# CIN recommender kernel on one core: the maps summed by VectorE straight from the accumulators, and event 4 of a tile turned into a split step

## The chip, the cores and the metric

One NeuronCore of a Trainium2 chip runs the whole program. The metric is the device time of one execution in microseconds (us), the median of several runs. The engines are TensorE (PE, with its weight loads as PEld), VectorE (DVE), ScalarE (ACT), GpSimd (POOL) and SyncE (SP), which only issues DMA here.

## The reference, cut to what matters

For 1024 samples, 39 embedding rows of 16 numbers are looked up (e). Two layers of a compressed interaction network follow, and a small tower of three matrix products:

```python
z0 = einsum('bid,bjd->bdij', x0, x0).reshape(B, D, 39*39)
cur0 = relu(einsum('bdk,kl->bld', z0, W0))            # 128 maps
next_h, direct0 = split(cur0, 2, axis=1)              # 64 and 64
z1 = einsum('bid,bjd->bdij', x0, next_h).reshape(B, D, 39*64)
cur1 = relu(einsum('bdk,kl->bld', z1, W1))            # 128 maps
result = concatenate([direct0, cur1], axis=1)
z = sum(result, axis=-1)                              # over the 16 dims
h = relu(concatenate([z, dense_ctx]) @ W_top1 + b_top1)
y = relu(h @ W_top2 + b_top2) @ W_top3
```

The changed part is how `sum(relu(...), axis=-1)` is formed for direct0 and for cur1, and in which precision path one chunk of the layer-1 product goes through TensorE.

## The kernel before, in words

**Tiles.** The batch is cut into 8 blocks of 128 samples. A block has 4 tiles, each of 4 of the 16 dims by 128 samples (512 columns). There are 32 tiles. Layer 0 of a tile accumulates in one PSUM bank, `acc[tile % 2]`, and layer 1 of the same tile in that same bank after it.

**Events.** The work of a tile is a string of events, `TILE_EVENTS = "FVR0F0FV0HTVWFF"` (line 59); the first two tiles use `FIRST_EVENTS`. Event 4 is the fifth letter. Letters:

- `F`: two chunks of layer 1 in plain fp32: two matmuls, each recorded as two, on `products` (`native`, L940).
- `V` and `W`: two chunks of layer 1 as a *split step*: ACT rounds the products to fp32r (`round_high`, L782, into `zh`), another engine takes the rest (`low1`, into `zl`), and TensorE does four fp32r matmuls on the high half (L982) and two on the low half (L989). For `V` the low half is made by POOL (L525), for `W` by VectorE (L636).
- `H`, `K`: the chunk left over, half plain and half split.
- `0`, `R`: layer 0 of the *next* tile. TensorE selects pairs of fields into a PSUM slot (`fill`, L922), ACT squares them twice, first into `zh` (L776) and then in place (L777), VectorE takes the low half (`low0`, L622; for `R` `low_rest`, L628), and TensorE does L950 and L957 (for `R` L966).
- `T`: transposes the embeddings of a tile two ahead (L915; VectorE's part is `split_x`, L604). `M`, `N`, `Y`: the tower, added to tiles 1 and 2 of a block.

**Order by leads.** Each engine walks the same list of events, in slots `e`. In slot `e` it does, in the order of its `slots_of`, what belongs to an event some slots ahead or behind. TensorE does event `e` itself, the low half of a `0` three slots late (`LAG0`), that of a `V` or `W` two late (`LAG1`), and last the `fill` of the event three ahead. ACT squares for event `e + 2`, and after that rounds for event `e + 3`. VectorE first takes low halves of `R`, `K`, `W` at `e + 1`, then multiplies for layer 1 at `e + 4` (`multiply`, L614), then takes the low half of a `0` at `e`, then `split_x`, `lay_out` and `sums`. POOL takes low halves of `V` and `H` at `e + 2`, and issues the gathers of the embedding tables in its free slots (L516). All engines wait by semaphores, each runs its own list strictly in order.

**Slots in PSUM.** There are two slots (`SLOTS = 2`). A `fill` may only start when the event two back among the users of slots was read: the fill for event 8 of a tile (a `0`) waits until VectorE has done `low0` of event 3.

**Maps.** ACT applies the relu: L798 for direct0 (64 rows), L805 for cur1 (128 rows), into `maps`, which keeps all 16 dims of a block. VectorE sums over the dims with reductions, two of 12 dims (L651) and a last one (L659) for each of the two kinds in a block, in slots given by `DIRECT_PARTS` and the like. `cur_ready` lets TensorE open layer 0 of the tile after next in that bank (at the `R` event), `direct_ready` lets it open layer 1 (at event 0 of the next tile).

The slots of ACT and of TensorE, in their core:

```python
            def slots_of(e, i):                     # ACT
                ...
                if kind_of(e + ACT_LEAD) in tuple(LAYER0):
                    square(e + ACT_LEAD, i)
                ...
                if kind_of(e + ROUND_LEAD) in ("V", "W"):
                    round_high(e + ROUND_LEAD, i)
```

Of the kernel before, what the change touches and what calls it, by code (L numbers as in the profile page):

```python
# [38 lines left out]
OWN = FULL0 - 1  # L39
PART = DIM - DT  # L40

# [16 lines left out]

TILE_EVENTS = "FVR0F0FV0HTVWFF"
FIRST_EVENTS = "FFR0F0FF0FKTWFF"  # L60
# [10 lines left out]
SLOTS = 2  # L71
NSPLIT = 9
NLOW = 8
NPROD = 10
# [15 lines left out]

DIRECT_PARTS, DIRECT_LAST = [(1, 14), (1, 15)], (2, 14)
CUR_PARTS, CUR_LAST = [(3, 6), (3, 13)], (0, 6)

# [121 lines left out]
def build(nc, ids, tables, places_in, small_in, counts_in, sel_in, fold_in, w0a_in, w0b_in, w1_in, dense_in, top1_in, b1_in, top2_in, b2_in,  # L215
# [59 lines left out]
    with ExitStack() as ctx:  # L275
        def sb(name, shape, dt=F32):
            return ctx.enter_context(nc.sbuf_tensor(name, shape, dt))

        def sem(name):
            return ctx.enter_context(nc.semaphore(name))  # L280
# [6 lines left out]
        xsel = sb("xsel", [KR, XSEL, COLS], F32R)  # L287
        maps = sb("maps", [P, 2, DIM + 1, P])
        products = sb("products", [P, NPROD, WIDE])
# [86 lines left out]
        cur_ready = sem("cur_ready")  # L376
        direct_part = sem("direct_part")
        cur_part = sem("cur_part")
        direct_feats = sem("direct_feats")
# [65 lines left out]
        def dims_of(which, tile):  # L445

            q = tile % QUARTERS
            at = q * DT + (q == QUARTERS - 1)
            return maps[:, which, at:at + DT, :].rearrange("p d b -> p (d b)")

# [124 lines left out]
        def _(dve):  # L575
# [70 lines left out]

            def sum_part(which, lo, n, b, i, ready, part):

                dve.wait_ge(ready, QUARTERS * b + QUARTERS - 1 + i * QUARTERS)
                dims = maps[lo:P, which, :, n * NEXT:n * NEXT + NEXT]  # L650
                dve.tensor_reduce(dims[:, PART, :], dims[:, 0:PART, :].rearrange("p d b -> p b d"), AX.X,  # L651
                                  ALU.add).then_inc(part, 1)

            def sum_last(which, feat, lo, b, i, ready, part, feats):
                dve.wait_ge(ready, QUARTERS * (b + 1) + i * QUARTERS)
                dve.wait_ge(part, 2 * (b + 1) + i * 2)
                if b > 0:
                    dve.wait_ge(filled, through("fills", first["M", b - 1], i))
                dve.tensor_reduce(feat[lo:P, :], maps[lo:P, which, PART:].rearrange("p d b -> p b d"), AX.X,  # L659
                                  ALU.add).then_inc(feats, 1)  # L660

# [18 lines left out]
            def sums(e, i):  # L680

                b, q, at = tile_slot(e)
                if (q, at) in DIRECT_PARTS:
                    sum_part(0, NEXT, DIRECT_PARTS.index((q, at)), b, i, direct_ready, direct_part)
                if (q, at) == DIRECT_LAST:
                    sum_last(0, feat_d, NEXT, b, i, direct_ready, direct_part, direct_feats)
                if (q, at) in CUR_PARTS:
                    sum_part(1, 0, CUR_PARTS.index((q, at)), b, i, cur_ready, cur_part)
                if (q, at) == CUR_LAST and b > 0:
                    sum_last(1, feat_c, 0, b - 1, i, cur_ready, cur_part, cur_feats)  # L690

# [67 lines left out]
        def _(act):  # L759
# [29 lines left out]
            def relu0(tile, i):  # L789
                a = acc[tile % 2]  # L790
                wait_split(act, last["0", tile], i)
                if tile >= 2:
                    act.wait_ge(multiplied, through("steps1", last["1", tile - 2], i))
                act.activation(hid[0:NEXT, tile % 2, :], a[0:NEXT], ACT.Relu)
                act.activation(hid[NEXT:P, tile % 2, :], a[0:NEXT], ACT.Relu).then_inc(hid_ready, 1)  # L795
                if tile >= QUARTERS and tile % QUARTERS == 0:
                    act.wait_ge(direct_feats, tile // QUARTERS + i)
                act.activation(dims_of(0, tile)[NEXT:P], a[NEXT:P], ACT.Relu).then_inc(direct_ready, 1)  # L798

            def relu1(tile, i):  # L800
                wait_split(act, split_of[tile], i)
                act.wait_ge(native_done, through("native", last["1", tile], i))
                if tile >= QUARTERS and tile % QUARTERS == 0:
                    act.wait_ge(cur_feats, tile // QUARTERS + i)
                act.activation(dims_of(1, tile), acc[tile % 2], ACT.Relu).then_inc(cur_ready, 1)  # L805

# [22 lines left out]
            def slots_of(e, i):  # L829
# [275 lines left out]
```

## Time and profile before

| what | us |
|---|---|
| median of 3 runs (786.3 to 790.1) | 786.35 |
| the profiled execution, its own time | 787.32 |
| its span in the trace | 785.5 |
| TensorE busy | 767.6 (98%) |
| VectorE busy | 681.4 (87%) |
| ScalarE busy | 483.4 (62%) |
| GpSimd busy | 551.6 (70%) |
| mean granted TensorE clock | 0.996 |

A busy time is the union of an engine's instructions. Matmul records overlap, since they are pipelined and their ends are modelled: what one costs is read from one start to the next, or from the chain of waits, not from its length.

### The profile page before, as it was taken

Reading aid. Unit: us, or ns where it says so; the run is one execution under the profiler, and the core shown is the slowest. Engines: PE = TensorE matmul, PEld = TensorE weight load, DVE = VectorE, ACT = ScalarE, POOL = GpSimd, SP = SyncE. Lnnn points to the kernel's source line nnn. Section 1 sums busy time; section 2 is a strip of 40 time slices with the busy share of each in tenths; the row PEclk is TensorE's granted clock in tenths of the full one; section 3 lists DMA queues with packets and bytes.
Section 4 is the critical chain, followed back from the end, with each engine's and each line's share of the span. In section 5 each row is a group of like instructions: output and inputs, shape, how many; then the busy total and the mean of one; then the engine's idle time right before and its main releaser. Section 6 shows DMA issues by size and latency. Waiting matters only on the chain.

```text
span 785.5 us, 10568 instructions
## 1 busy us (share of the span) xinstructions
PE 767.6 (98%) x2970; PEld 509.8 (65%) x2970; DVE 681.4 (87%) x638; ACT 483.4 (62%) x669; POOL 551.6 (70%) x416
## 2 busy tenths in 40 slices
PE   6889999999999999999999999999999999999997
PEld 6855566666666666666666666667666666666664
DVE  6677899979898899988999798988999889997984
ACT  2454566766666666666567666666666666676642
POOL 6677278888788778888788887887788873343341
PEclk9989999999999999999999999999999999999999
DMA  8399999998989799997999989998999989999891
GB/s 281 88 210 223 242 251 249 240 241 233 261 214 248 186 233 241 251 265 192 246 247 251 239 192 268 232 247 195 262 253 246 222 207 256 231 244 227 217 253 28
DMA packets 70608, 178.96 MB, mean 228 GB/s; under 512 B 22392, under 2 KB 27468, under 8 KB 70325
## 3 DMA queue, kind: packets, MB, share of 16 engines
q1 hardware_dynamic: 61237, 176.22, 89.1%
q0 software_dynamic: 9344, 2.41, 2.9%
q8 instruction: 13, 0.21, 0.1%
q14 instruction: 14, 0.11, 0.1%
HBM read 175.92 MB, written 2.63 MB: 227 GB/s over the span
## 4 chain that ended last, share of the span: by engine, by line
PE 94%; DVE 1%; POOL 1%; ACT 1%; DMA 1%; issue 1%; SPq 0%; ACTq 0%; POOLq 0%
PE psum L940 39%; PE psum L982 14%; PE psum L950 11%; PE psum L989 7%; PE psum L922 6%; PE psum L957 6%; PE psum L896 2%; PE psum L904 2%; PE psum L915 2%; PE psum L996 1%; PE psum L1028 1%; PE psum L966 1%; PE psum L973 1%; DMA products<-small_dram 1%; PE psum L974 1%; POOL rows L516 1%
## 5 line engine op out<-in xcount | busy, mean ns | idle before, releaser
L614 DVE TENSOR_TENSOR products<-products,psum 128x1024 f32<-128x1024 f32 x320 | 380.3, 1213 | 23.3 <-ACT psum L795 15.2
L516 POOL DMA_INDIRECT rows<-tbl_dram,ids_now x292 | 298.5, 1022 | 80.4 <-issue 66.9
L940 PE MATMUL psum<-products,w 128*128 128x512 f32 x728 | 343.7, 594 | 2.4 <-DVE products L614 2.4
L525 POOL TENSOR_TENSOR zl<-products,zh 128x1024 fp32r<-128x1024 f32 x90 | 214.3, 2381 | 118.9 <-ACT zh L782 118.1
L940 PEld LDWEIGHTS psum<-products,w 128*128 128x128 f32 x728 | 137.6, 189 | 111.4 <-issue 94.2
L776 ACT ACTIVATE zh<-psum 128x1024 fp32r<-128x1024 f32 (+1 forms) x128 | 117.3, 917 | 106.9 <-PE psum L922 106.8
L782 ACT CAST zh<-products 128x1024 fp32r<-128x1024 f32 x122 | 124.6, 1045 | 70.8 <-DVE products L614 70.8
L622 DVE TENSOR_TENSOR zl<-psum,zh 128x1024 fp32r<-128x1024 f32 x96 | 116.9, 1218 | 15.7 <-ACT psum L777 15.6
L777 ACT ACTIVATE psum<-psum 128x1024 f32<-128x1024 f32 (+1 forms) x128 | 116.2, 908 | 0.8
L982 PE MATMUL psum<-zh,w1h 128*128 128x512 f32 x244 | 108.2, 443 | 0.0
L922 PE MATMUL psum<-xsel,sel 104*128 104x512 f32 (+1 forms) x224 | 98.6, 510 | 2.2 <-DVE zl L622 1.4
L982 PE MATMUL psum<-zh,w1l 128*128 128x512 f32 x244 | 95.9, 393 | 0.0
L950 PE MATMUL psum<-zh,w0h 128*128 128x512 f32 x192 | 88.6, 461 | 0.0
L989 PE MATMUL psum<-zl,w1h 128*128 128x512 f32 x244 | 85.2, 435 | 0.0
L950 PE MATMUL psum<-zh,w0l 128*128 128x512 f32 x192 | 75.7, 394 | 0.0
L957 PE MATMUL psum<-zl,w0h 128*128 128x512 f32 x192 | 71.1, 453 | 0.0
L636 DVE TENSOR_TENSOR zl<-products,zh 128x1024 fp32r<-128x1024 f32 x32 | 62.6, 1955 | 0.4 <-ACT zh L782 0.3
L922 PEld LDWEIGHTS psum<-xsel,sel 104*128 104x128 f32 (+1 forms) x224 | 41.3, 185 | 31.7 <-issue 23.1
L989 PEld LDWEIGHTS psum<-zl,w1h 128*128 128x128 f32 x244 | 45.9, 189 | 21.0 <-issue 12.0
L982 PEld LDWEIGHTS psum<-zh,w1l 128*128 128x128 f32 x244 | 45.9, 188 | 16.5 <-issue 7.4
L982 PEld LDWEIGHTS psum<-zh,w1h 128*128 128x128 f32 x244 | 45.9, 188 | 16.5 <-issue 7.4
L628 DVE TENSOR_TENSOR zh<-psum,zh 12x512 fp32r<-12x512 f32 x32 | 22.1, 689 | 36.1 <-ACT psum L777 35.9
(78 smaller groups left out, 645.7 us busy)
## 6 DMA issues: line engine op xcount, KB each, us to landing
products<-x_dram SPq DMA_DIRECT2D x320, 256.0 KB, 6.6
products<-x_dram SPq DMA_DIRECT2D x640, 128.0 KB, 7.0
rows<-tbl_dram,ids_now POOLq DMA_INDIRECT x292
x_dram<-xrows SPq DMA_DIRECT2D x32, 80.0 KB
products<-small_dram SPq DMA_DIRECT2D x1, 1600.0 KB, 6.9
w<-w_dram SPq DMA_DIRECT2D x1, 1280.0 KB, 12.7
top<-top_dram SPq DMA_DIRECT2D x2, 512.0 KB
products<-w0a_dram SPq DMA_DIRECT2D x1, 448.0 KB, 7.5
```

Source lines behind the costliest of these rows:

```text
L516: pool.indirect_dma_start(rows[:, f * DIM:(f + 1) * DIM], None, tables[f], bass.IndirectOffsetOnAxis(ap=ids_now[:, f:f + 1], axis=0)).then ...
L525: pool.tensor_tensor(zl[:, lo(e), :], products[:, prod(e), :], zh[:, half(e), :].bitcast(F32), ALU.subtract).then_inc(low_p, 1)
L614: dve.tensor_tensor(to, to, hid[:, tile % 2:tile % 2 + 1, :].to_broadcast([P, PAIR, COLS]), ALU.mult).then_inc(multiplied, 1)
L622: dve.tensor_tensor(zl[:, lo(e), :], slot_of(e).rearrange("p a b -> p (a b)"), zh[:, half(e), :].bitcast(F32), ALU.subtract).then_inc(low_ ...
L776: act.activation(zh[0:r, half(e), 0:n * COLS], src, ACT.Square).then_inc(high0_ready, 1)
L782: act.copy(zh[:, half(e), :], products[:, prod(e), :]).then_inc(rounded, 1)
L922: ins = pe.matmul(to[0:r, n, :], sel[:, c + n, 0:r], xsel[:, tile % XSEL, :], start=True, stop=True)
L940: ins = pe.matmul(acc[tile % 2], w1[:, c + n, :], products[:, prod(e), n * COLS:(n + 1) * COLS], start=(opens(e) and n == 0), stop=(closes ...
L950: pe.matmul(acc[tile % 2], w[:, c + n, :], zh[:, half(e), n * COLS:(n + 1) * COLS], start=False, stop=False)
L957: ins = pe.matmul(acc[tile % 2], w0h[:, c + n, :], zl[:, lo(e), n * COLS:(n + 1) * COLS], start=False, stop=(closes(e) and n == PAIR - 1))
L982: pe.matmul(acc[tile % 2], w[:, split_chunks.index(c), n, :], zh[:, half(e), n * COLS:(n + 1) * COLS], start=False, stop=False)
L989: ins = pe.matmul(acc[tile % 2], w1h[:, split_chunks.index(c), n, :], zl[:, lo(e), n * COLS:(n + 1) * COLS], start=False, stop=(low_closes ...
```

## The change

VectorE now applies the relu and adds over the quarters of a block in one instruction from the accumulator (`add_relu`), 64 rows for direct0 and 128 rows for cur1, once each a tile; after the fourth quarter it adds the 4 remaining dims in two steps (`over_dims`). ACT's L798 and L805 and VectorE's four kinds of reductions go. `maps` keeps 4 + 2 dims in place of 17. Event 4 of `TILE_EVENTS` turns from `F` into `W` (tiles 2 to 31), with one buffer more for `zh` and for `zl`.

```diff
-TILE_EVENTS = "FVR0F0FV0HTVWFF"
+TILE_EVENTS = "FVR0W0FV0HTVWFF"
-NSPLIT = 9
-NLOW = 8
+NSPLIT = 10
+NLOW = 9
-DIRECT_PARTS, DIRECT_LAST = [(1, 14), (1, 15)], (2, 14)
-CUR_PARTS, CUR_LAST = [(3, 6), (3, 13)], (0, 6)
+DIRECT_LAG = RELU_LAG + 1
+CUR_LAG = 1
-        maps = sb("maps", [P, 2, DIM + 1, P])
+        maps = sb("maps", [P, 2, DT + DT // 2, P])
-            def sum_part(which, lo, n, b, i, ready, part):
...
-            def sum_last(which, feat, lo, b, i, ready, part, feats):
...
+            def add_relu(which, lo, tile, i, ready):
+                sums = maps[lo:P, which, 0:DT, :].rearrange("p d b -> p (d b)")
+                if tile % QUARTERS == 0:
+                    dve.tensor_scalar(sums, acc[tile % 2][lo:P], 0.0, None, ALU.max).then_inc(ready, 1)
+                else:
+                    dve.wait_ge(ready, tile + i * QUARTERS)
+                    dve.scalar_tensor_tensor(sums, acc[tile % 2][lo:P], 0.0, sums, ALU.max,
+                                             ALU.add).then_inc(ready, 1)
+            def over_dims(which, feat, lo, b, i, ready, pairs_ready, feats):
                 dve.wait_ge(ready, QUARTERS * (b + 1) + i * QUARTERS)
+                pairs = maps[lo:P, which, DT:DT + DT // 2, :]
+                dve.tensor_tensor(pairs, maps[lo:P, which, 0:DT // 2, :], maps[lo:P, which, DT // 2:DT, :],
+                                  ALU.add).then_inc(pairs_ready, 1)
+                dve.wait_ge(pairs_ready, b + 1 + i)
                 if b > 0:
                     dve.wait_ge(filled, through("fills", first["M", b - 1], i))
+                dve.tensor_tensor(feat[lo:P, :], pairs[:, 0, :], pairs[:, 1, :], ALU.add).then_inc(feats, 1)
             def sums(e, i):
+                for tile in range(TILES):
+                    if last["0", tile] + DIRECT_LAG == e:
+                        wait_split(dve, last["0", tile], i)
+                        dve.wait_ge(hid_ready, tile + 1 + i * QUARTERS)
+                        add_relu(0, NEXT, tile, i, direct_ready)
...
+                    if last["1", tile] + CUR_LAG == e:
+                        wait_split(dve, split_of[tile], i)
+                        dve.wait_ge(native_done, through("native", last["1", tile], i))
+                        add_relu(1, 0, tile, i, cur_ready)
...
-                act.activation(dims_of(0, tile)[NEXT:P], a[NEXT:P], ACT.Relu).then_inc(direct_ready, 1)
-
-            def relu1(tile, i):
...
-                act.activation(dims_of(1, tile), acc[tile % 2], ACT.Relu).then_inc(cur_ready, 1)
...
-                for tile in range(TILES):
-                    if last["1", tile] + 1 == e:
-                        relu1(tile, i)
```

**Where the instructions stand.** The same place of the program, the passage from tile 2 to tile 3 (events 0 to 5 of tile 3), on three engines. Line numbers are each kernel's own.

VectorE before. `products` is a multiply, `zl<-psum` the low half of a `0`, `zh<-psum` that of the `R`:

```order
L614 TENSOR_TENSOR products<-products,psum 128x1024 [waits spread2]
L628 TENSOR_TENSOR zh<-psum,zh 12x512 [waits squared]
L614 TENSOR_TENSOR products<-products,psum 128x1024 [waits spread3]
L614 TENSOR_TENSOR products<-products,psum 128x1024 [waits spread4]
L622 TENSOR_TENSOR zl<-psum,zh 128x1024 [waits squared,split0_done]
L614 TENSOR_TENSOR products<-products,psum 128x1024 [waits spread5]
```

VectorE in the changed kernel:

```order
L608 TENSOR_TENSOR products<-products,psum 128x1024 [waits spread2]
L648 SCALAR_TENSOR_TENSOR maps<-psum,maps 128x512 [waits cur_ready,native_done,split1_done]
L622 TENSOR_TENSOR zh<-psum,zh 12x512 [waits squared]
L608 TENSOR_TENSOR products<-products,psum 128x1024 [waits spread3]
L630 TENSOR_TENSOR zl<-products,zh 128x1024 [waits rounded,split1_done]
L608 TENSOR_TENSOR products<-products,psum 128x1024 [waits spread4]
L616 TENSOR_TENSOR zl<-psum,zh 128x1024 [waits squared,split0_done]
L608 TENSOR_TENSOR products<-products,psum 128x1024 [waits spread5]
```

Two instructions are new: the sum of cur1 ahead of the `R`'s low half, and the low half of event 4 (`zl<-products,zh`), which stands behind the multiply of event 6 and ahead of the multiply of event 7 and of the low half of event 3.

ScalarE before, from the squares of the `R` on. The two ACTIVATE of a pair are the squares of one event, CAST is a rounding:

```order
L776 ACTIVATE zh<-psum 76x512 [waits split0_done,filled]
L777 ACTIVATE psum<-psum 76x512
L805 ACTIVATE maps<-psum 128x512 [waits native_done,split1_done]
L776 ACTIVATE zh<-psum 128x1024 [waits split0_done,filled]
L777 ACTIVATE psum<-psum 128x1024
L776 ACTIVATE zh<-psum 128x1024 [waits split0_done,filled]
L777 ACTIVATE psum<-psum 128x1024
L782 CAST zh<-products 128x1024 [waits split1_done,multiplied]
```

ScalarE in the changed kernel:

```order
L778 ACTIVATE zh<-psum 76x512 [waits split0_done,filled]
L779 ACTIVATE psum<-psum 76x512
L778 ACTIVATE zh<-psum 128x1024 [waits split0_done,filled]
L779 ACTIVATE psum<-psum 128x1024
L784 CAST zh<-products 128x1024 [waits split1_done,multiplied]
L778 ACTIVATE zh<-psum 128x1024 [waits split0_done,filled]
L779 ACTIVATE psum<-psum 128x1024
L784 CAST zh<-products 128x1024 [waits split1_done,multiplied]
```

The relu of cur1 is gone, and the rounding of event 4 stands between the squares of event 3 and those of event 5.

TensorE in the changed kernel, from event 4 to the low halves of events 3 and 4. In the kernel before, two rows `L940` stand in place of the first four, and the last two are absent:

```order
L971 MATMUL psum<-zh,w1h 128x512 [waits rounded]
L971 MATMUL psum<-zh,w1l 128x512
L971 MATMUL psum<-zh,w1h 128x512
L971 MATMUL psum<-zh,w1l 128x512
L939 MATMUL psum<-zh,w0h 128x512 [waits high0_ready]
L939 MATMUL psum<-zh,w0l 128x512
L939 MATMUL psum<-zh,w0h 128x512
L939 MATMUL psum<-zh,w0l 128x512
L911 MATMUL psum<-xsel,sel 128x512 [waits low_v]
L911 MATMUL psum<-xsel,sel 128x512
L946 MATMUL psum<-zl,w0h 128x512 [waits low_v]
L978 MATMUL psum<-zl,w1h 128x512 [waits low_w]
```

The fill of event 8 (`psum<-xsel,sel`) stands between the high half of event 4 and its low half.

## Rows read from the trace of the kernel before

**Rows 1.** The page: busy time, share of the span and instructions of each engine.

```profile
PE 767.6 (98%) x2970; PEld 509.8 (65%) x2970; DVE 681.4 (87%) x638; ACT 483.4 (62%) x669; POOL 551.6 (70%) x416
```

**Rows 2.** Waits: engine, line waited for: us in total, times, longest us.

```profile
PE psum L940 <- DVE products L614: 2.4, 1, 2.4
PE psum L922 <- DVE zl L622: 1.4, 1, 1.4
```

**Rows 3.** The chain of waits in one tile, 436 to 446 us: start, us, what.

```profile
438.54 0.93 PE psum L982 x4
...
440.17 0.47 PE psum L989 x2
...
441.55 1.72 PE psum L940 x4
```

**Rows 4.** Timeline of ACT in that tile: start, us, engine, line, operation.

```profile
439.58 1.02 ACT L777 ACTIVATE psum<-psum 128x1024 f32<-128x1024 f32 x1
440.52 1.02 ACT L776 ACTIVATE zh<-psum 128x1024 fp32r<-128x1024 f32 x1
442.37 1.04 ACT L782 CAST zh<-products 128x1024 fp32r<-128x1024 f32 x1
```

**Rows 5.** Timeline of VectorE: the `R` of the tile before, then that tile.

```profile
415.80 0.69 DVE L628 TENSOR_TENSOR zh<-psum,zh 12x512 fp32r<-12x512 f32 x1 [0.97 <-ACT psum L777]
...
437.70 0.69 DVE L628 TENSOR_TENSOR zh<-psum,zh 12x512 fp32r<-12x512 f32 x1 [2.32 <-ACT psum L777]
438.42 2.35 DVE L614 TENSOR_TENSOR products<-products,psum 128x1024 f32<-128x1024 f32 x2
440.69 1.22 DVE L622 TENSOR_TENSOR zl<-psum,zh 128x1024 fp32r<-128x1024 f32 x1
```

**Rows 6.** Timeline of TensorE in that tile, from the end of event 5's matmuls.

```profile
443.80 0.40 PE L950 MATMUL psum<-zh,w0l 128*128 128x512 f32 x1
444.04 0.63 PE L922 MATMUL psum<-xsel,sel 104*128 104x512 f32 x2
```

**Rows 7.** VectorE's low half of a `W` beside gathers alone, and behind POOL's own.

```profile
64.58 1.23 DVE L636 TENSOR_TENSOR zl<-products,zh 128x1024 fp32r<-128x1024 f32 x1 [0.26 <-ACT zh L782]
65.49 1.13 POOL L516 DMA_INDIRECT rows<-tbl_dram,ids_now  x1 [0.30 <-issue]
...
748.54 2.38 POOL L525 TENSOR_TENSOR zl<-products,zh 128x1024 fp32r<-128x1024 f32 x1
749.15 2.85 DVE L636 TENSOR_TENSOR zl<-products,zh 128x1024 fp32r<-128x1024 f32 x1
435.48 2.36 POOL L525 TENSOR_TENSOR zl<-products,zh 128x1024 fp32r<-128x1024 f32 x1 [0.16 <-ACT zh L782]
```

**Rows 8.** Timelines: a low half and the fill that waited; a wait in the tower.

```profile
35.50 1.23 DVE L622 TENSOR_TENSOR zl<-psum,zh 128x1024 fp32r<-128x1024 f32 x1 [1.16 <-ACT psum L777]
36.78 1.08 PE L922 MATMUL psum<-xsel,sel 104*128 104x512 f32 x2 [1.41 <-DVE zl L622]
...
776.82 0.46 PE L896 MATMUL psum<-feat_c,top 128*128 128x128 f32 x2 [1.57 <-DVE feat_c L659]
```

**Rows 9.** Stretches: us, busy (x) of PE, PEld, DVE, ACT, POOL, then PEclk, DMA.

```profile
392.34:484.20 91.86, 91.86 (x350) 60.75 (x349) 82.31 (x75) 60.42 (x83) 74.06 (x56) 1.00 0.97 237
36.00:42.00 6.00, 5.22 (x18) 4.04 (x19) 3.62 (x4) 4.32 (x6) 4.52 (x5) 0.72 0.79 195
778.00:780.00 2.00, 0.84 (x8) 0.65 (x6) 0.00 (x0) 1.12 (x5) 0.00 (x0) 1.00 0.00 0
```

**Rows 10.** Groups by line and shape: count, busy us, mean ns.

```profile
L651 DVE TENSOR_REDUCE maps<-maps 128x64 f32<-128x768 f32 x16 | 24.0, 1502 | 0.0
L659 DVE TENSOR_REDUCE feat_c<-maps 128x128 f32<-128x640 f32 x8 | 10.4, 1305 | 0.9 <-ACT maps L805 0.9
L805 ACT ACTIVATE maps<-psum 128x512 f32<-128x512 f32 x32 | 18.7, 585 | 7.7 <-PE psum L940 7.7
L747 DVE TENSOR_TENSOR w1l<-w,w1h 128x256 fp32r<-128x256 f32 x4 | 1.4, 408 | 0.0
```

More of the change, by code:

```diff
@@ L39 @@
 OWN = FULL0 - 1
-PART = DIM - DT
 CH1 = -(-FIELDS // 2)
@@ L376, in build @@
         cur_ready = sem("cur_ready")
-        direct_part = sem("direct_part")
-        cur_part = sem("cur_part")
+        direct_pairs = sem("direct_pairs")
+        cur_pairs = sem("cur_pairs")
         direct_feats = sem("direct_feats")
@@ L443, in tile_slot @@
             return b, QUARTERS, at
[L445 to L449, printed above, removed]
         def place_of(e):
@@ L645, in low_last @@
                                   zh[:, half(e), 0:COLS].bitcast(F32), ALU.subtract).then_inc(low_w, 1)
-            def sum_part(which, lo, n, b, i, ready, part):
[L649 to L652, printed above, removed]
-            def sum_last(which, feat, lo, b, i, ready, part, feats):
+            def add_relu(which, lo, tile, i, ready):
[7 more added lines that the diff above has]
+            def over_dims(which, feat, lo, b, i, ready, pairs_ready, feats):
                 dve.wait_ge(ready, QUARTERS * (b + 1) + i * QUARTERS)
-                dve.wait_ge(part, 2 * (b + 1) + i * 2)
+                pairs = maps[lo:P, which, DT:DT + DT // 2, :]
+                dve.tensor_tensor(pairs, maps[lo:P, which, 0:DT // 2, :], maps[lo:P, which, DT // 2:DT, :],
+                                  ALU.add).then_inc(pairs_ready, 1)
+                dve.wait_ge(pairs_ready, b + 1 + i)
                 if b > 0:
                     dve.wait_ge(filled, through("fills", first["M", b - 1], i))
-                dve.tensor_reduce(feat[lo:P, :], maps[lo:P, which, PART:].rearrange("p d b -> p b d"), AX.X,
-                                  ALU.add).then_inc(feats, 1)
+                dve.tensor_tensor(feat[lo:P, :], pairs[:, 0, :], pairs[:, 1, :], ALU.add).then_inc(feats, 1)
             def slots_of(e, i):
@@ L680, in sums @@
             def sums(e, i):
[L682 to L690, printed above, removed]
+                for tile in range(TILES):
[3 more added lines that the diff above has]
+                        add_relu(0, NEXT, tile, i, direct_ready)
+                        if tile % QUARTERS == QUARTERS - 1:
+                            over_dims(0, feat_d, NEXT, tile // QUARTERS, i, direct_ready, direct_pairs, direct_feats)
+                    if last["1", tile] + CUR_LAG == e:
+                        wait_split(dve, split_of[tile], i)
+                        dve.wait_ge(native_done, through("native", last["1", tile], i))
+                        add_relu(1, 0, tile, i, cur_ready)
+                        if tile % QUARTERS == QUARTERS - 1:
+                            over_dims(1, feat_c, 0, tile // QUARTERS, i, cur_ready, cur_pairs, cur_feats)
             def place_hot(n):
@@ L795, in relu0 @@
                 act.activation(hid[NEXT:P, tile % 2, :], a[0:NEXT], ACT.Relu).then_inc(hid_ready, 1)
-                if tile >= QUARTERS and tile % QUARTERS == 0:
-                    act.wait_ge(direct_feats, tile // QUARTERS + i)
-                act.activation(dims_of(0, tile)[NEXT:P], a[NEXT:P], ACT.Relu).then_inc(direct_ready, 1)
-            def relu1(tile, i):
[L801 to L804, printed above, removed]
-                act.activation(dims_of(1, tile), acc[tile % 2], ACT.Relu).then_inc(cur_ready, 1)
             def copy_y(e, b, i):
```

## The prediction

> **What bounds the kernel now.** I read the page first: TensorE is busy 98% of the span, VectorE 87% [rows 1]. Then the waits: past the first 50 us TensorE waits for nobody in a tile, the two longest waits for VectorE are single ones of 2.4 and 1.4 us at the start [rows 2]. Then the chain of waits in one ordinary tile, where every piece is TensorE's, end to end. So time is won only by fewer TensorE us, and lost by anything that arrives at TensorE too late. Last I laid the timelines of ACT, VectorE and TensorE in one tile side by side [rows 4 to 6], because the change puts a new instruction into two strict queues; there one must see how much earlier than needed each result comes. The four tiles of a block take 91.86 us with VectorE busy for 82.31 [rows 9], and the tiles repeat this pattern: from one `R` to the next 437.70 - 415.80 = 21.9 us [rows 5], and some 2 more in the two tiles of a block with tower work.
>
> **The change, part by part.**
>
> *Event 4 from F to W on TensorE.* The chain shows F as 1.72 us, the high half of a split step as 0.93 and the low half as 0.47 [rows 3]. A W costs 1.40, so 0.32 us less in each of the 30 tiles 2 to 31: 9.6 us if all else keeps up. But only the high half stands ahead of the fill of event 8; the low half comes behind it. TensorE thus reaches that fill 1.72 - 0.93 = 0.79 us earlier than now, and still has 0.47 to do.
>
> *The rounding of event 4 on ACT.* It stands behind both squares of event 3. The second starts at 439.58 and the next ACT instruction follows at 440.52 [rows 4]; that place goes to the new rounding, 1.04 us by the row of its kind, so it ends at 441.56. It cannot come earlier: the squares wait for a fill that TensorE does after event 0. The squares of event 5 then start about 0.95 later, which nobody feels, since VectorE wants them after more than that.
>
> *The low half of event 4 on VectorE.* It stands behind the multiply of event 6. VectorE starts two multiplies at 438.42 and the next instruction at 440.69, so one takes 1.13 start to start [rows 5]: only the first of the two, that of event 6, is ahead of the low half, so VectorE is free for it at 439.55, but the rounding comes at 441.56. VectorE waits 2.0 us, and behind it in its queue wait the multiply of event 7 and the low half of event 3, which now starts at 440.69. How long the low half takes is bounded by 1.23 us beside gathers alone and 2.85 behind a POOL low half [rows 7]. I take 1.23 (1.14 to the next start): at this place POOL's low half of event 1 is over (435.48 + 2.36), and that of event 7 needs the multiply that is queued behind; only gathers remain. Thus: low half 441.60, multiply 442.74, low half of event 3 from 443.87 to 445.09.
>
> *The fill of event 8.* It needs a PSUM slot that this low half of event 3 frees. A fill that waited for the same line started 0.05 us after it ended (35.50 + 1.23, then 36.78) [rows 8]. So it starts at 445.14, where it now starts at 444.04 [rows 6]: 1.10 us later. TensorE's low half of event 4 adds its 0.47 behind it. The 0.79 us saved are spent waiting. A tile becomes 1.10 + 0.47 = **1.57 us longer**, and since all of it hangs on event 0 of the same tile, nothing is caught up later. It holds where a tile has both W at event 4 and layer 0 of a next tile: tiles 2 to 30, 29 times, 45.5 us. Tile 31 has no layer 0 and keeps the gain, -0.32.
>
> *The sums on VectorE.* Out go 68 us of reductions (16 of 1.50 us in the first shape, as many of nearly the same length with 64 rows, 8 and 8 of 1.3) [rows 10]. In come 64 instructions from PSUM of 512 columns, for which the nearest row is that of the `R`'s low half, 0.69 us [rows 5]: 44 us; and 16 pairs of small adds, 0.41 us for the first by the 256-column row [rows 10] and about 0.3 for the second by half of it plus its overhead: 11 us. That is 13 us less, while 30 low halves of 1.14 add 34. In a block VectorE goes from 82.3 to about 85 us busy, against 98.1 of a block then; there is room. The sum of cur1 waits for the last F of the tile and stands ahead of the `R`'s low half; VectorE idles 2.32 us there now, until ACT's squares of `R` are there [rows 5]: 0.69 us fit in. The same slack takes late arrivals, and the new wait for the rounding takes 2.0 more. The sum of direct0 frees TensorE's event 0; counted on from 445.09 through VectorE's queue it ends about 0.8 us before that is wanted. I cost both at nothing; if that cover is gone (a low half of event 12 that meets POOL's for longer) it is up to 0.5 us a tile, kept in the range.
>
> *ACT's relus.* They go (585 ns each for cur1) [rows 10]; ACT was not waited for there, so 0. At the very end the path relu, last reduction (0.585 + 1.305) becomes 0.69 + 0.41 + 0.3 [rows 10]: -0.5.
>
> *Sum* against the profiled execution, 787.3: + 45.5 - 0.3 - 0.5 = 832.0. The median of the runs is 1.0 lower, so I say 831.
>
> **The rivals.**
>
> *A. The pinch as above*, 831, chance 0.52.
>
> *B. The stalls pull TensorE's clock down.* TensorE would idle from 443.41 (the last L950 begins at 443.80, is 0.40 long and comes 0.79 earlier) to 445.14: 1.73 us in every tile. At the start an idle of 1.41 us was followed by a mean granted clock of 0.72 in 36 to 42 us: TensorE fell from 2.4 to 1.2 GHz for a while, 6 x 0.28 = 1.7 us of full clock lost [rows 8, 9]. Against it: an idle of 1.57 us in the tower was followed by 1.00 [rows 8, 9]. If half of 29 stalls bring such a fall: + 25, 856; if all: 881. The Trainium skill ("TensorE: Matmul & The Clock Gate", the section "A second HAM failure mode: psum-queue depth-cycling") says that short idles between groups of matmuls, repeated in each iteration, are enough to make the clock swing; by that rule the dearer end, 881, would come out. The trace shows one fall after such an idle and one idle without, so it bears the rule out by half. Chance 0.22.
>
> *C. The new low half meets POOL's, or VectorE's queue slips further.* If it takes 1.96, the mean of the 32 existing ones, each tile is 0.73 longer: 852; at 2.85, 878. Row for row this needs a POOL low half at 441.6, and none can be there. The Trainium skill ("SBUF — State Buffer", the section "SBUF: two separate sides") says that of a VectorE instruction with two SBUF inputs and a GpSimd one the first to start holds the port for its whole length; the trace agrees, as the 2.85 us one ended 1.07 after POOL's end [rows 7]. Chance 0.13.
>
> *D. The cover holds and the relief shows.* This needs the low half of event 3 to be at TensorE by 443.25 (444.04 - 0.79), that is 1.9 us earlier than I count: for instance if the rounding were done before the squares of event 3. Then 787.3 - 9.6 - 0.5, less 1.0 = 776. Against it stands the order of the instructions itself. Chance 0.06. The point from which it decides: the margin of that fill is now 444.04 - (440.69 + 1.22) = 2.1 us, and the change uses 0.79 of it on TensorE and 3.18 on VectorE.
>
> *E. A part of the stall only*, between 780 and 812, if I misread one lead: 0.07.
>
> **How the numbers follow.** Half a per cent, 4 us, is about what a measurement can tell from no change. Slower by more: A, B, C and most of E, 0.91. Faster: D, 0.05. Within: 0.04. The range: A with its direct0 slack and gate costs reaches from 815 (1.0 us a tile) to 845, C's mean to 852, B with half the falls to 856, somewhat more of them to 862. So 812 to 862, which leaves out D, the dear ends of B and C and part of E.
>
> **What would show it.** In the profile after: idle of TensorE before L911 (`fill`) put down to VectorE's `zl` L616, 29 times some 1.7 us, near 50 us in total; idle of VectorE before L630 put down to ACT `zh` L784, some 2 us in 29 tiles; L630 of event 4 at 1.2 us; TensorE from one `R` to the next 23.5 us in ordinary tiles; TensorE's low half L978 behind the fill. B shows as PEclk of 0.5 to 0.9 in stretches right after these idles, C as a mean of L630 near 2 us at this place. The prediction is wrong if TensorE shows no wait for L616, or if the tile's period is below 22.

## The result and the profile after

The changed kernel takes **838.4 us** (median of 4, 836.6 to 839.8) against 786.4: ratio 1.063, interval 1.059 to 1.066. The forecast was 831 in 812 to 862, slower. Its profiled execution took 839.76 us, with a span of 837.9, 52.4 over the span before. Where a run lies more than 1.5% above the fastest of its kernel it counts as slow and is left out of the ratio, though not out of the median.

The page, busy time by engine, answers to [rows 1]:

```profile
PE 773.5 (92%) x3030; PEld 513.7 (61%) x3030; DVE 704.7 (84%) x717; ACT 477.1 (57%) x636; POOL 568.2 (68%) x416
```

TensorE falls from 98 to 92% of the span: of the 52.4 us, 46.5 are idle time of TensorE. The waits (us in total, times, longest) say for whom, and answer to [rows 2]:

```profile
PE psum L911 <- DVE zl L616: 42.0, 30, 1.5
DVE zl L630 <- ACT zh L784: 47.7, 29, 2.0
PE psum L929 <- DVE maps L645: 6.2, 2, 4.1
DVE products L608 <- DMA products<-x_dram: 14.0, 24, 1.5
```

L911 is the fill, L616 the low half of a `0`, L630 that of a `W`, L784 a rounding. The first two are a pair: in 29 tiles VectorE waits 1.6 us on average for the rounding of event 4 (1.95 to 2.02 in most of them, some 1.2 in about one of four), and in as many TensorE waits 1.4 us for the low half of event 3 behind it (one of the 30 is the old wait at the start). One tile, 564.7 to 575 us, on ACT, VectorE and TensorE, in the places of [rows 4 to 6]:

```profile
564.70 0.59 ACT L778 ACTIVATE zh<-psum 76x512 fp32r<-76x512 f32 x1 [1.08 <-PE psum L911]
...
567.80 1.02 ACT L779 ACTIVATE psum<-psum 128x1024 f32<-128x1024 f32 x1
568.74 1.04 ACT L784 CAST zh<-products 128x1024 fp32r<-128x1024 f32 x1
```

```profile
564.39 0.69 DVE L645 TENSOR_SCALAR maps<-psum 128x512 f32<-128x512 f32 x1
565.91 0.69 DVE L622 TENSOR_TENSOR zh<-psum,zh 12x512 fp32r<-12x512 f32 x1 [0.84 <-ACT psum L779]
566.63 1.22 DVE L608 TENSOR_TENSOR products<-products,psum 128x1024 f32<-128x1024 f32 x1
569.81 1.23 DVE L630 TENSOR_TENSOR zl<-products,zh 128x1024 fp32r<-128x1024 f32 x1 [1.96 <-ACT zh L784]
570.95 1.21 DVE L608 TENSOR_TENSOR products<-products,psum 128x1024 f32<-128x1024 f32 x1
572.09 1.22 DVE L616 TENSOR_TENSOR zl<-psum,zh 128x1024 fp32r<-128x1024 f32 x1
```

```profile
571.56 0.39 PE L939 MATMUL psum<-zh,w0l 128*128 128x512 f32 x1
573.36 0.72 PE L911 MATMUL psum<-xsel,sel 104*128 104x512 f32 x2 [1.41 <-DVE zl L616]
573.92 0.62 PE L946 MATMUL psum<-zl,w0h 128*128 128x512 f32 x2
```

Read down: the rounding of event 4 ends at 569.78 behind the squares of event 3, the low half starts 0.03 later after 1.96 us of idle, then come a multiply and the low half of event 3, which ends at 573.31, and 0.05 later TensorE's fill. Counted from ACT's first square of `R`, the low half starts at 5.11 and the fill at 8.66 us. In the kernel before the fill started 7.56 after that square, which is this line (the fill at 444.04 is in [rows 6]):

```profile
436.48 0.59 ACT L776 ACTIVATE zh<-psum 76x512 fp32r<-76x512 f32 x1 [1.08 <-PE psum L922]
```

The fill is 1.10 us later, as the forecast had it. The table compares the two profiled executions by intervals, each from ACT's first square of one `R` to that of the next; the one at 541.13 to 564.70 is 23.57 long, against 21.9 before:

| stretch of the changed kernel | intervals | longer than before, us |
|---|---|---|
| start to the `R` at 121.09, tile 2's pinch in it | | 4.4 |
| 121.09 to 143.66 | 1 | 0.3 |
| 143.66 to 390.34, 492.25 to 787.64 | 22 | 1.64 to 1.68 each, 36.6 in all |
| 390.34 to 492.25 | 4 | 2.01, 3.86, 2.33, 1.86, 10.1 in all |
| after the last `R` | | 1.1 |

These add up to 52.4. The regular part is the pinch. Three stretches (us, then busy of PE, PEld, DVE, ACT, POOL, then PEclk, DMA share, GB/s) answer to [rows 9]:

```profile
404.00:466.00 62.00, 56.67 (x211) 36.51 (x210) 52.29 (x52) 34.26 (x46) 44.37 (x33) 1.00 1.05 217
541.13:564.70 23.57, 22.09 (x81) 14.33 (x80) 22.10 (x22) 14.56 (x19) 18.77 (x14) 1.00 0.95 234
517.58:616.08 98.50, 92.64 (x357) 61.27 (x356) 85.94 (x86) 59.91 (x79) 76.85 (x56) 1.00 0.89 225
```

A block takes 98.50 us in place of 91.86, with TensorE idle for 5.9 of them and its granted clock at 1.00 in all three rows. The first row is the stretch with the extra 3.4 us; more on it below.

### The profile page after: what moved, and what is told of

It is laid out like the page before. It is cut to its first block, busy times and chain, and to the rows that moved or that the text cites. A ratio compares the mean times of both kernels' runs of the same rounds, so it can differ in the third digit from the quotient of the medians.

```text
span 837.9 us, 10883 instructions
## 1 busy us (share of the span) xinstructions
PE 773.5 (92%) x3030; PEld 513.7 (61%) x3030; DVE 704.7 (84%) x717; ACT 477.1 (57%) x636; POOL 568.2 (68%) x416
## 4 chain that ended last, share of the span: by engine, by line
PE 68%; DVE 10%; issue 9%; ACT 7%; DMA 3%; SPq 2%; ACTq 0%; DVEq 0%
PE psum L929 28%; PE psum L971 10%; PE psum L978 6%; PE psum L946 5%; PE psum L911 5%; DVE zl L616 4%; PE psum L939 4%; DVE products L608 4%; ACT zh L784 3%; DMA products<-x_dram 3%; ACT psum L779 2%; SPq L462 2%; PE psum L885 2%; PE psum L893 2%; PE psum L904 2%
## 5 line engine op out<-in xcount | busy, mean ns | idle before, releaser
L510 POOL DMA_INDIRECT rows<-tbl_dram,ids_now x292 | 313.2, 1072 | 80.5 <-issue 67.7
L929 PE MATMUL psum<-products,w 128*128 128x512 f32 x608 | 287.7, 595 | 6.6 <-DVE maps L645 6.2
L784 ACT CAST zh<-products 128x1024 fp32r<-128x1024 f32 x152 | 156.0, 1045 | 133.6 <-DVE products L608 133.3
L929 PEld LDWEIGHTS psum<-products,w 128*128 128x128 f32 x608 | 114.9, 190 | 99.6 <-issue 79.2
L911 PE MATMUL psum<-xsel,sel 104*128 104x512 f32 (+1 forms) x224 | 100.5, 519 | 42.8 <-DVE zl L616 42.0
L971 PE MATMUL psum<-zh,w1h 128*128 128x512 f32 x304 | 134.3, 442 | 1.1
L630 DVE TENSOR_TENSOR zl<-products,zh 128x1024 fp32r<-128x1024 f32 x62 | 93.0, 1500 | 47.7 <-ACT zh L784 47.7
L616 DVE TENSOR_TENSOR zl<-psum,zh 128x1024 fp32r<-128x1024 f32 x96 | 116.9, 1217 | 4.8 <-ACT psum L779 4.7
L971 PE MATMUL psum<-zh,w1l 128*128 128x512 f32 x304 | 119.8, 394 | 0.0
L978 PE MATMUL psum<-zl,w1h 128*128 128x512 f32 x304 | 103.5, 426 | 0.0
L911 PEld LDWEIGHTS psum<-xsel,sel 104*128 104x128 f32 (+1 forms) x224 | 38.7, 184 | 81.3 <-DVE zl L616 54.9
L939 PE MATMUL psum<-zh,w0h 128*128 128x512 f32 x192 | 77.1, 401 | 0.0
L939 PE MATMUL psum<-zh,w0l 128*128 128x512 f32 x192 | 75.7, 394 | 0.0
L971 PEld LDWEIGHTS psum<-zh,w1h 128*128 128x128 f32 x304 | 57.1, 188 | 29.9 <-ACT zh L784 12.1
L767 ACT CAST xsel<-psum 40x512 fp32r<-40x512 f32 x32 | 18.6, 581 | 59.8 <-PE psum L904 59.8
```

The source lines that it names most:

```text
L510: pool.indirect_dma_start(rows[:, f * DIM:(f + 1) * DIM], None, tables[f], bass.IndirectOffsetOnAxis(ap=ids_now[:, f:f + 1], axis=0)).then ...
L616: dve.tensor_tensor(zl[:, lo(e), :], slot_of(e).rearrange("p a b -> p (a b)"), zh[:, half(e), :].bitcast(F32), ALU.subtract).then_inc(low_ ...
L784: act.copy(zh[:, half(e), :], products[:, prod(e), :]).then_inc(rounded, 1)
L911: ins = pe.matmul(to[0:r, n, :], sel[:, c + n, 0:r], xsel[:, tile % XSEL, :], start=True, stop=True)
L929: ins = pe.matmul(acc[tile % 2], w1[:, c + n, :], products[:, prod(e), n * COLS:(n + 1) * COLS], start=(opens(e) and n == 0), stop=(closes ...
L939: pe.matmul(acc[tile % 2], w[:, c + n, :], zh[:, half(e), n * COLS:(n + 1) * COLS], start=False, stop=False)
```

## The experiments

The theory after the result: the whole regular loss is the chain rounding of event 4, its low half, low half of event 3, fill of event 8. The rivals: VectorE has too much work in any order, or the sums carry part of the loss. In the diffs, lines of the changed kernel are marked as removed. Each median stands beside its own runs of the kernel before, 787.7 to 788.0.

**The two parts alone.** First the sums:

```diff
-TILE_EVENTS = "FVR0W0FV0HTVWFF"
+TILE_EVENTS = "FVR0F0FV0HTVWFF"
-NSPLIT = 10
-NLOW = 9
+NSPLIT = 9
+NLOW = 8
```

> Only the sums of the change: event 4 stays F, the rings keep 9 and 8 buffers, VectorE sums from the accumulators. Pinch theory (all the loss sits in the split step at event 4): near the kernel before, 788 us (+2.2 at the start, where TensorE's first layer-1 matmul waits for the new sum of direct0 behind two multiplies; -0.5 at the end), no wait of TensorE for a low half in a tile. Rival (the sums on VectorE carry a part of the 52 us): 795 or more, with waits of TensorE for VectorE's sums in many tiles.

Measured 790.3, ratio 1.004 (1.002 to 1.006). Apart from the start (3.1 us over the first six intervals) and one stretch around 415 to 440 us (3.3), every interval but one (0.06) equals the one before the change to 0.02 us. Part of the start is the clock: the granted clock from 30 to 60 us was 0.83 here and 0.89 in the kernel before. Then the split step alone, a diff against the kernel before:

```diff
-TILE_EVENTS = "FVR0F0FV0HTVWFF"
+TILE_EVENTS = "FVR0W0FV0HTVWFF"
-NSPLIT = 9
-NLOW = 8
+NSPLIT = 10
+NLOW = 9
```

> Only the split step at event 4, with the rings of 10 and 9; the relus and the reductions stay as in the kernel before. Pinch theory: the fill of event 8 waits for the low half of event 3 in 29 tiles, 1.66 us a tile as in the changed kernel: 786.4 + 48 - 0.3 = 834 us. Rival (the split step is a gain of 9.6 us and the sums cost 60): 777.

Measured 833.6, ratio 1.058 (1.056 to 1.061), with the regular intervals longer by 1.61 to 1.68 and the same two waits (its numbering is that of the kernel before: L922 the fill, L622 and L636 the low halves, L782 the rounding):

```profile
DVE zl L636 <- ACT zh L782: 54.2, 30, 2.0
PE psum L922 <- DVE zl L622: 42.3, 30, 1.5
```

So the loss belongs to the split step, and the sums are nearly neutral.

**One order on VectorE.** The same work, with the low half of event 4 behind that of event 3:

```diff
-                if kind_of(e + LOW_LEAD) == "W":
+                if kind_of(e + LOW_LEAD) == "W" and kind_of(e) != "0":
                     low1(e + LOW_LEAD, i)
                 if kind_of(e + MULT_LEAD) in tuple(LAYER1):
                     multiply(e + MULT_LEAD, i)
                 if kind_of(e + LOW0_LEAD) == "0":
                     low0(e + LOW0_LEAD, i)
+                if kind_of(e + LOW_LEAD) == "W" and kind_of(e) == "0":
+                    low1(e + LOW_LEAD, i)
```

> The changed kernel with one order changed on VectorE: the low half of event 4 stands behind the multiply of event 7 and the low half of event 3, no longer ahead of them. Pinch theory: the low half of event 3 comes at its old place, the fill of event 8 no longer waits, a tile takes 21.6 us and the kernel 786.4 - 9.6 + 2.2 - 0.5 = 779 us (776 to 783). Rival (VectorE has too much work, whatever its order): its work is unchanged, so the time stays over 800. Rival (clock): as the pinch theory, but with the granted clock below 1 in the changed kernel only.

Measured 789.1, ratio 1.001 (0.999 to 1.003). The pinch is gone, which refutes the rival of too much work, but so is the gain: my 779 was wrong. A regular interval is that of the kernel before to 0.04 us (0.05 to 0.09 shorter after the last gathers; two intervals from 347 to 396 us are 0.40 and 1.02 longer), where 0.35 less was expected. What took the 0.35 is the row (L973 the high half, L786 the rounding)

```profile
PEld psum L973 <- ACT zh L786: 12.1, 27, 0.5
```

TensorE's weight loads for the high half of event 4 wait 0.45 us for its rounding, a wait that in the changed kernel was there as well (the same 12.1 us) and cost nothing, since the fill waited longer behind it. What this wait takes back is inferred here; e5_both_orders, which removes it, bears it out.

**One order on ACT.** The low half stays ahead; the rounding of event 4 moves one slot forward:

```diff
+            def early(e):
+                return kind_of(e) == "W" and kind_of(e - 2) == "R"
...
-                if kind_of(e + ROUND_LEAD) in ("V", "W"):
+                if kind_of(e + ROUND_LEAD) in ("V", "W") and not early(e + ROUND_LEAD):
                     round_high(e + ROUND_LEAD, i)
+                if early(e + ROUND_LEAD + 1):
+                    round_high(e + ROUND_LEAD + 1, i)
```

> The changed kernel with one order changed on ACT: the rounding of event 4 is done one slot earlier, ahead of the squares of event 3, in the place that the relu of cur1 had. VectorE keeps its order, low half of event 4 ahead of that of event 3. Pinch theory: the low half of event 4 starts 3.1 us after ACT's square of R in place of 5.1, that of event 3 ends at 6.6, and the fill of event 8, wanted at 6.8, does not wait or by under 0.2 us: 779 to 785 us. Rival (the extra 1.14 us on VectorE ahead of the low half of event 3 is itself the cause, not the wait for ACT): 29 waits of 1 us, over 800.

Median 792.4, lowest 785.0, ratio 1.001 (0.998 to 1.004). In quiet stretches three intervals of four are 0.28 to 0.39 shorter than before the change, the fourth 0.37 to 0.49 longer. In that fourth tile the adds of `over_dims` stand ahead of `R`'s low half, and TensorE's fill of event 8 waits 0.43 to 0.50 us (the longest of the row is the old wait at the start):

```profile
PE psum L916 <- DVE zl L616: 6.3, 11, 1.4
```

The wait for ACT was the cause of most of the stall: with it gone the same low half ahead of the same multiply costs nothing in three tiles of four. The median lies above the forecast. In the profiled execution a stretch of slow DMA takes some 8 us, without which it would be near 786; the other executions were not traced.

**Both orders.** The two edits above together.

> The changed kernel with both orders changed: the rounding of event 4 ahead of the squares of event 3 on ACT, and its low half behind the low half of event 3 on VectorE. Pinch theory: neither TensorE's high half of event 4 (late by up to 0.5 us for its rounding with only VectorE's order changed) nor the fill of event 8 (late by 0.4 to 0.8 us in one tile of four with only ACT's order changed) waits; each of 29 tiles is 0.35 us shorter than before the change, 10 us in all, and the start costs 2.8: 779 to 782 us. Rival (VectorE has too much work): waits move elsewhere, 786 or more.

Measured **782.1**, lowest 779.3, ratio 0.991 (0.988 to 0.994): faster than both kernels. The regular intervals are 0.35 to 0.38 shorter than before the change (0.29 to 0.32 in three of them), as computed from F and W. One interval is 1.23 longer: VectorE waited for DMA and TensorE 1.25 us for VectorE. One tile of it, ACT, VectorE, TensorE, shows the order that works:

```profile
527.83 1.04 ACT L786 CAST zh<-products 128x1024 fp32r<-128x1024 f32 x1
528.89 1.03 ACT L780 ACTIVATE zh<-psum 128x1024 fp32r<-128x1024 f32 x1
529.82 1.02 ACT L781 ACTIVATE psum<-psum 128x1024 f32<-128x1024 f32 x1
```

```profile
530.93 1.22 DVE L616 TENSOR_TENSOR zl<-psum,zh 128x1024 fp32r<-128x1024 f32 x1
532.06 1.22 DVE L630 TENSOR_TENSOR zl<-products,zh 128x1024 fp32r<-128x1024 f32 x1
```

```profile
533.21 0.39 PE L946 MATMUL psum<-zh,w0l 128*128 128x512 f32 x1
533.44 0.63 PE L918 MATMUL psum<-xsel,sel 104*128 104x512 f32 x2
533.91 0.39 PE L953 MATMUL psum<-zl,w0h 128*128 128x512 f32 x1
```

The rounding is over when the squares of event 3 start, its low half runs behind that of event 3, and the fill follows TensorE's last matmul without a gap.

**The sum of direct0 one slot earlier**, on top of both orders:

```diff
-DIRECT_LAG = RELU_LAG + 1
+DIRECT_LAG = RELU_LAG
```

> As e5_both_orders, and VectorE's sum of direct0 one slot earlier (behind the multiply of event 15, ahead of that of event 16). Pinch theory: the same per tile; the start gets back one multiply of 1.13 us ahead of the first sum of direct0 and some slow clock after it: 1.5 us less than e5_both_orders, 777 to 780 us. Rival: no difference.

Measured 786.9, ratio 0.998 (0.996 to 1.000), worse than without it. The same edit on the sums alone:

> As e1_sums_alone, with the sum of direct0 one slot earlier. If the 2.8 us at the start are the wait of TensorE's first layer-1 matmul for that sum behind a multiply: that wait falls from 4.1 us by 1.1 and the time by 1 to 2 us. Rival (the start's loss has another cause): the same as e1_sums_alone, 790.

Measured 798.3, ratio 1.011 (1.006 to 1.016). Both expectations failed. The wait at the start stays 4.1 us: between the two slots no multiply stands in tile 0, so the sum did not move ahead of anything there. And once in a block VectorE's first add of `over_dims`, with two operands in SBUF, now starts inside POOL's low half (timelines of e6_both_direct_early, VectorE then POOL):

```profile
507.16 1.91 DVE L654 TENSOR_TENSOR maps<-maps 128x256 f32<-128x256 f32 x1
509.11 0.29 DVE L659 TENSOR_TENSOR feat_c<-maps 128x128 f32<-128x128 f32 x1
509.43 0.69 DVE L622 TENSOR_TENSOR zh<-psum,zh 12x512 fp32r<-12x512 f32 x1
```

```profile
506.43 2.36 POOL L519 TENSOR_TENSOR zl<-products,zh 128x1024 fp32r<-128x1024 f32 x1 [1.02 <-ACT zh L786]
```

It takes 1.91 us where two-operand work of that size takes 0.41 [rows 10] (and some 1.1 at its old place), and the `R`'s low half behind it makes TensorE wait 0.54. One interval of four is 0.8 us longer than in the same kernel without the edit, in both pairs, some 6 us over seven blocks; the wait of 0.54 is two thirds of it. In e8_sums_direct_early that is not the whole of the 12.8 us over the span before: the start and a stretch of slow DMA near 585 to 632 us, with the granted clock at 0.83 from 610 to 620, make up the rest.

**Both orders with the old sums**, a diff against the kernel before: `W` at event 4, the rings of 10 and 9, and the two orders.

> The kernel before with only the split step at event 4 and both orders changed; relus on ACT and reductions on VectorE stay. If the sums from the accumulators are what makes room for the split step: waits of TensorE for VectorE, over 783 us, since VectorE has 13 us more to do. If they are not needed: 786.4 - 10 = 776 to 778 us, and no loss at the start, so below e6_both_direct_early.

Measured 784.9, ratio 0.996 (0.993 to 1.000). Between the two expectations: a block gains 0.4 us, where it gains 1.44 with the new sums. Among its waits, TensorE waits for ACT's relu of cur1 at `R` in five of the blocks, 0.20 to 0.26 us. The new sums are worth about 1 us a block to the split step. What they cost at the start is 1 to 3 us up to the sixth `R`, part of it clock (next experiment).

**The start.** On top of both orders, in tile 0 alone, the sum of direct0 goes ahead of the first multiplies:

```diff
                 if opens(e):
                     dve.wait_ge(hid_ready, tile + 1 + i * QUARTERS)
+                    if tile == 0:
+                        wait_split(dve, last["0", 0], i)
+                        add_relu(0, NEXT, 0, i, direct_ready)
...
-                    if last["0", tile] + DIRECT_LAG == e:
+                    if last["0", tile] + DIRECT_LAG == e and tile > 0:
```

> e5_both_orders, and in tile 0 alone VectorE's sum of direct0 stands ahead of its first multiplies, not behind two of them. If the 2 us at the start are that sum behind two multiplies of 1.13 us: TensorE's first layer-1 matmul starts 1.4 us or more earlier, 780.5 us. Rival (the start's loss is the slow clock or the data): no change against e5_both_orders, 782.

Median 783.6, lowest 776.9, ratio 0.993 (0.990 to 0.996); against both orders alone (782.1, 779.3) the medians don't tell them apart. The traces tell more. TensorE's first layer-1 matmul in e5_both_orders, then in this kernel (whose profiled execution, at 789.3 us, had a stretch of slow DMA):

```profile
48.30 3.78 PE L936 MATMUL psum<-products,w 128*128 128x512 f32 x4 [4.12 <-DVE maps L645]
```

```profile
47.28 1.27 PE L939 MATMUL psum<-products,w 128*128 128x512 f32 x2 [3.08 <-DVE products L611]
```

It starts 1.0 us earlier. Against the kernel before, the first two intervals sum to 0.75 us more here and to 2.85 in e5_both_orders. Not all of these 2.1 us belong to the sum, since the clock differed too. From 30 to 60 us, in e5_both_orders, in this kernel and in the changed kernel, the column before the last two is the granted clock:

```profile
30.00:60.00 30.00, 23.66 (x87) 15.70 (x85) 17.39 (x17) 15.01 (x20) 22.57 (x24) 0.83 0.78 202
30.00:60.00 30.00, 24.69 (x92) 16.28 (x91) 18.56 (x18) 17.16 (x23) 22.71 (x24) 0.89 0.81 183
30.00:60.00 30.00, 23.66 (x91) 15.83 (x89) 18.23 (x18) 16.26 (x22) 22.58 (x24) 0.89 0.78 176
```

The changed kernel, with the sum behind two multiplies and the clock of this one, has 1.53 there, and e4_round_early with the same clock 1.81. So the place of the sum is worth about 1 us and the clock the other 1.1. That the sum behind two multiplies holds TensorE up is shown by the matmul's start; the gain in the time lies within the spread of the runs.

**GpSimd in place of VectorE.**

```diff
-TILE_EVENTS = "FVR0W0FV0HTVWFF"
+TILE_EVENTS = "FVR0V0FV0HTVWFF"
```

> The changed kernel with event 4 as V in place of W: GpSimd takes the low half, VectorE never waits for the rounding of event 4. Pinch theory: TensorE has no wait for the low half of event 3 any more, and a tile is 0.1 to 0.3 us shorter than before the change, if GpSimd keeps up: 781 to 786 us. Rival (GpSimd becomes the bound: 9.6 us more beside 74 busy of 91.9 in a block, and gaps between its gathers): waits of TensorE for GpSimd's low halves, 795 or more.

Measured 813.5, ratio 1.032 (1.027 to 1.036): the rival, though not by the way it was put. TensorE waits for GpSimd 4.2 us in all; GpSimd is busier (77% of the span against 68), and its low halves run where VectorE's remaining two-operand instructions do, and those slow down:

```profile
L630 DVE TENSOR_TENSOR zl<-products,zh 128x1024 fp32r<-128x1024 f32 x32 | 101.4, 3168 | 0.3 <-ACT zh L784 0.3
L654 DVE TENSOR_TENSOR maps<-maps 128x256 f32<-128x256 f32 x8 | 16.1, 2013 | 0.3
```

The low half of event 12 takes 3.17 us on average. VectorE is 734 us busy, 30 more than in the changed kernel with 30 instructions fewer, and TensorE waits for the low half of `R` 12 times, 12.1 us. That is 2.0 of the 3.8 us by which a block is longer than before the change; the rest is spread over smaller waits and was not taken apart. In the last block, which has no gathers, an interval is 0.04 to 0.08 shorter than before the change.

**The same two kernels once more**, for their traces.

> The kernel before, once more, for its profile: whether it too has a stretch of some 60 us in which VectorE waits for the spread of the products again and again, as the changed kernel has from 404 to 466 us. If such stretches come by chance to any kernel, it may show one, and TensorE then loses less than 3 us by it. If they belong to the sums: none.

> The changed kernel, once more, for its profile. Pinch theory: 1.66 us a tile in 28 tiles again, to 0.03 us. If the stretch of waits for the spread of the products is chance, it sits elsewhere or is absent, and the span is 834 to 838 us; if it belongs to the program, it sits from 404 to 466 us again.

The kernel before took 788.2 us, span 786.3, with intervals equal to the first profile's to 0.01 us from tile 1 on; its first two are 2.8 us shorter and the stretch after its last `R` is 3.8 longer. The start varies with the clock, in the first profile of the kernel before and in this one:

```profile
30.00:60.00 30.00, 25.44 (x91) 16.43 (x91) 19.30 (x19) 18.16 (x24) 22.69 (x24) 0.89 0.82 191
30.00:60.00 30.00, 25.24 (x103) 16.44 (x102) 21.50 (x21) 18.49 (x25) 22.68 (x25) 1.00 0.81 206
```

VectorE waits 16 times for the spread of the products, 8 of them in the last tile, and no dense stretch. The changed kernel took 843.9, span 842.1; the regular intervals are again 1.64 to 1.69 longer, and the stretch is there again, from 404 to 470 us, now worth 6.0 us:

```profile
DVE products L608 <- DMA products<-x_dram: 18.0, 25, 1.7
```

In that stretch TensorE waited 2.13 us for the sum of direct0, and then the granted clock fell, the only time after the first 60 us in either profile of this kernel:

```profile
443.13 1.12 PE L929 MATMUL psum<-products,w 128*128 128x512 f32 x2 [2.13 <-DVE maps L645]
444.00:448.00 4.00, 4.00 (x10) 2.42 (x9) 3.49 (x6) 1.80 (x3) 3.55 (x3) 0.57 1.03 200
```

At 0.57 for 4 us, 1.7 us of full clock are lost, which is most of the distance between 6.0 and the 3.4 of the first profile. A wait of 2.04 us for the same sum in the first profile brought no fall (1.00 from 404 to 466).

## Why the prediction was right, and what it missed

- *What bounds the kernel*: right. With the pinch undone and the split step kept, the intervals follow TensorE's own work to some 0.03 us a tile.
- *F against W*: 0.32 predicted, 0.35 to 0.38 measured where nothing waits (e5_both_orders).
- *The rounding*: predicted to end 5.08 us after ACT's first square of `R`, and it did. Undoing its place (e4_round_early) undid most of the stall.
- *The low half on VectorE*: 1.23 us taken between bounds of 1.23 and 2.85, measured 1.22 or 1.23 in all tiles. VectorE's wait of 2.0 was 1.96 in ordinary tiles, and some 1.2 where the adds of `over_dims` stand ahead of it.
- *The fill*: 1.10 us later, measured 1.10. A tile: 1.57 predicted, **1.66** measured. The term that was mis-sized is what stands behind the wait, 0.47 in the forecast. From the fill to the next matmuls TensorE takes 573.92 - 573.36 = 0.56 us after its stop, and 533.91 - 533.44 = 0.47 where it did not stop (e5_both_orders). Over all tiles the two are 0.57 and 0.47. A stop costs about 0.1 us on top of the wait: 29 tiles, 2.6 us.
- *TensorE ahead of the fill*: missed. It was to reach the fill 0.79 us earlier, and reached it 0.46 earlier (its last L939 starts 6.86 after the square, L950 started 7.32 after it). The forecast had the rounding end at 441.56 where the high half of event 4 was wanted at 441.55, and took this for no wait; in the traces the high half starts 5.13 after the square, where the F started 4.91 after it, and its first matmul is another 0.1 slower. The time did not feel it, since the fill waited longer, but it is the 0.35 us that e3_low_behind did not get back.
- *The sums, costed at nothing*: right in the tile (e1_sums_alone), missed at two places. At the start the sum of direct0 stands behind two multiplies: 2.6 us later than before at the `R` at 96.58, the last ahead of a pinch, in this pair of profiles, with the granted clock from 30 to 60 us at 0.89 in both; the interval from 121.09 gives most of it back (0.3 longer in place of 1.66), and 1.3 are left. And a direct0 sum in VectorE's queue stands behind multiplies that wait for DMA: in the stretch from 404 to 466 us TensorE's event 0 waited 2.04 us for it, once. In the kernel before, ACT did this part beside VectorE. I named this slack (0.8 us) and put its loss at up to 0.5 us a tile in the range, but not in the sum.
- *Rival B, the clock*: it did not come by the stops of the pinch. TensorE's idle is 1.41 us in one piece, not 1.73, since its high half of event 4 comes late. These idles, once a tile, left the granted clock at 1.00 (the mean from 60 to 837 us of the first profile). One fall came all the same, in e12_after_again, behind an idle of 2.13 us for the sum of direct0. The rule on short idles that I weighed from the Trainium skill ("TensorE: Matmul & The Clock Gate", "A second HAM failure mode: psum-queue depth-cycling") does not show in the regular tiles of this kernel's traces.
- *Rival C*: not at this instruction, right as a mechanism. The Trainium skill's rule of the held port ("SBUF — State Buffer", "SBUF: two separate sides") is borne out by L654 at 1.91 us in e6_both_direct_early, which ends 0.28 after POOL's low half (509.07 and 508.79), and by 3.17 us in e10_low_by_gpsimd.
- *Rival D*: it needed the rounding ahead of the squares; that edit (with the other) gave the relief, 782 and not 776. In the profiled execution the start and one interval with slow DMA account for 4 us of the difference.

The sum against the profiled execution, 832.0 predicted and 839.8 measured, thus misses 2.6 us of restarts, 3.4 of the DMA stretch and some 1.3 at the start; the rest, under 0.5, lies mainly behind the last `R`.

What stays open: why the stretch of slow DMA sits at 404 us in both executions of the changed kernel and near 370 to 470 in e1_sums_alone and e4_round_early. It is not bound to that place: e9_first_sum_first has it near 460 to 540 us, e8_sums_direct_early near 585 to 632, e3_low_behind and e5_both_orders a slight one near 350 and 380, e6_both_direct_early and e10_low_by_gpsimd none. The four traces with the old sums have none ahead of the last tile. In it the DMA engines are busier than in the tiles ahead of it and yet move hardly more: first 306 to 404 us of the changed kernel, then 380 to 440 and 404 to 466 us of the kernel before, to be read beside the row 404 to 466 above (busy share 1.05, 217 GB/s):

```profile
306.00:404.00 98.00, 92.13 (x355) 60.86 (x354) 85.05 (x85) 59.39 (x79) 76.86 (x55) 1.00 0.86 210
380.00:440.00 60.00, 60.00 (x226) 39.75 (x225) 54.28 (x48) 38.64 (x53) 48.74 (x36) 1.00 1.03 250
404.00:466.00 62.00, 62.00 (x235) 41.03 (x234) 55.19 (x52) 40.86 (x58) 50.53 (x39) 1.00 0.94 230
```

The new sums also move other buffers in SBUF; whether that matters was not tried.

## What to carry to other kernels

A step moved between engines has two prices: its length, and what stands behind it in a strict queue while it waits for its own input. Look up for each new instruction when its input can be there at the earliest, and which of the instructions behind it has the least margin; here a 1.2 us instruction that waited 2.0 us sat in front of one with 2.1 us of margin, and turned a gain of 10 us into a loss of 48. When such a loss is undone, the next wait behind it appears (here the wait of 0.45 us for a rounding, which had been hidden), so undo the orders one by one and then together.

## What was not expected of the hardware

- A stop of TensorE of 1.4 us costs 0.1 us more than the wait itself.
- A small add with both operands in SBUF (128x256) takes 0.41 us alone and up to 2.4 us when it starts just behind the start of a GpSimd low half; its mean in e10_low_by_gpsimd is 2.0.
- With the same DMA work in the program, 16 engines at a busy share of 1.05 moved 217 GB/s over the 62 us from 404, and at 1.03 they moved 250 from 380 to 440 us in the kernel before.
- Two executions of the kernel before differ by 2.8 us at the start, with a granted clock of 0.89 and 1.00 from 30 to 60 us.
